# The order of weight loads on SyncE in the second attention of a two-layer block

## What was changed

From the eighth head (number 7) on, SyncE issues a head's query, key and value weights in front of the output weights of two heads back; before, a head's output weights followed its own query, key and value weights. The output weights of heads 5 and 6 so come after the other weights of heads 7 and 8, and those of the last two heads come at the end.

```diff
             k1["sync"](sp, mo["down_done"])
             a1["sync_out"](sp, 4)
-            a1["sync_out"](sp, 5)
-            a1["sync_out"](sp, 6)
             for h in range(7, a1["heads"]):
                 a1["sync"](sp, h)
+                a1["sync_out"](sp, h - 2)
+            for h in range(a1["heads"] - 2, a1["heads"]):
                 a1["sync_out"](sp, h)
```

## What the kernel has to compute

```python
def _mxfp4_matmul(x, codes, scales, block_size=32):
    return x @ (codes * jnp.repeat(scales, block_size, axis=0))
...
q = _mxfp4_matmul(x, wq_codes, wq_scales) + bq      # k, v likewise
q = q.reshape(B, S, NUM_HEADS, HEAD_DIM)
...
scores = jnp.einsum('bqhd,bkhd->bhqk', q, k) / jnp.sqrt(jnp.float32(HEAD_DIM))
attn = jax.nn.softmax(scores, axis=-1)
out = jnp.einsum('bhqk,bkhd->bqhd', attn, v).reshape(B, S, NUM_HEADS * HEAD_DIM)
return _mxfp4_matmul(out, wo_codes, wo_scales) + bo
```

## Where the time went without the edit

| what | value |
|---|---|
| time, median of 3 runs | 208.47 us (208.19 to 208.74) |
| the profiled execution: its own time / span of its slowest core | 209.35 us / 207.6 us (core 1) |
| spans of cores 0 to 7 | 205.4, 207.6, 206.7, 204.5, 206.1, 204.2, 205.2, 207.1 us |
| TensorE busy / VectorE busy, of core 1's span | 92% / 76% |
| chain of waits, whole span | TensorE 71%, VectorE 12%, DMA 6% |
| DMA `a_w_raw`, from issue to landing, core 1 | 4.0 to 10.5 us, median 6.2 us |
| DMA rate in the slices from 124.5 to 160.9 us | 205, 277, 204, 257, 301, 234, 275 GB/s |
| granted TensorE clock in the stretches from 110.5 to 180.0 us | 1.00 |

### Its profile

One profiled execution on the slowest core, in us unless ns is written; L12 is line 12 of the kernel. 1 busy time (PEld: TensorE's weight loads), 2 busy tenths in 40 slices (PEclk: granted clock), 3 DMA queues, 4 the chain that ended last, 5 costly groups with the idle time before them and its releaser, 6 DMA issues.

```text
span 207.6 us, 4171 instructions; the slowest of 8 cores (204.2 to 207.6 us)
## 1 busy us (share of the span) xinstructions
PE 192.0 (92%) x1374; PEld 170.1 (82%) x1374; DVE 157.0 (76%) x386; ACT 110.7 (53%) x367; POOL 113.9 (55%) x126
## 2 busy tenths in 40 slices
PE   7599999989979999999998999999999998899991
PEld 7566666567869899999988989999899997876890
DVE  0267999794378486968678799799899878679854
ACT  2019698967450654173605878857677764145020
POOL 3159776846741758469513575587567782116202
PEclk9799999999999999999999999999999999999998
DMA  6970699500998942956900738968978100000001
GB/s 129 263 198 8 125 238 300 199 3 0 231 253 240 337 139 54 247 162 185 270 0 3 211 84 205 277 204 257 301 234 275 36 5 2 0 0 3 0 0 51
DMA packets 18423, 29.74 MB, mean 143 GB/s; under 512 B 2753, under 2 KB 7394, under 8 KB 18402
## 3 DMA queue, kind: packets, MB, share of 16 engines
q1 hardware_dynamic: 18402, 29.47, 50.5%
HBM read 29.18 MB, written 0.29 MB: 142 GB/s over the span
## 4 chain that ended last, share of the span: by engine, by line
PE 71%; DVE 12%; DMA 6%; issue 4%; POOL 3%; ACT 2%; SPq 1%; POOLq 0%; DVEq 0%
PE scores L92 18%; PE bank L350 5%; PE scores L493 5%; PE bank L1009 5%; PE bank L1406 4%; PE scores L81 3%; DMA a_w_raw<-in_a_w 3%; DMA p_w<-in_a_w 3%; PE bank L756 3%; PE scores L1908 2%; PE scores L1377 2%; PE bank L1396 2%; PE scores L714 2%; PE scores L485 2%; PE scores L1009 2%
## 5 line engine op out<-in xcount | busy, mean ns | idle before, releaser
L425 ACT ACTIVATE a_probs<-scores,a_negmax 128x128 f32<-128x128 f32 x64 | 22.6, 380 | 4.3 <-DVE a_negmax L432 4.3
L188 POOL TENSOR_TENSOR ln_rstd<-ln_var_eps,minus_half 128x1 f32<-128x1 f32 x12 | 6.6, 552 | 31.4 <-DVE ln_var_eps L136 31.4
L1168 POOL TENSOR_TENSOR a_w_lo<-a_w_full,a_w_hi 128x512 fp32r<-128x512 f32 x16 | 21.2, 1325 | 4.5 <-ACT a_w_hi L1158 4.5
L852 POOL TENSOR_TENSOR m_w_lo<-m_w_raw,m_w_hi 128x1024 fp32r<-128x1024 f32 x8 | 19.0, 2377 | 8.2 <-ACT m_w_hi L844 7.7
L1240 POOL TENSOR_TENSOR a_normed<-a_probs,a_recip 128x256 f32<-128x256 f32 x16 | 11.4, 710 | 19.5 <-DVE a_recip L1301 19.4
L415 POOL TENSOR_TENSOR a_scaled<-a_probs,a_factor 128x1024 f32<-128x1024 f32 x8 | 17.5, 2182 | 6.0 <-DVE a_factor L462 6.0
L1261 ACT ACTIVATE a_probs<-scores,a_negmax 128x128 f32<-128x128 f32 x32 | 11.5, 366 | 16.0 <-DVE a_negmax L1290 16.0
L1143 DVE TENSOR_TENSOR a_w_full<-a_w_raw 128x512 f32<-128x512 f32 x16 | 16.3, 1019 | 1.5 <-DMA a_w_raw<-in_a_w 1.5
L1908 PE MATMUL scores<-ones 128*128 128x128 f32 x100 | 14.7, 298 | 1.1 <-DVE ones L2058 1.1
L1908 PEld LDWEIGHTS scores<-ones 128*128 128x128 f32 x100 | 13.6, 211 | 1.5 <-DVE ones L2058 1.1
L350 PE MATMUL bank<-p_xT,p_w 128*128 128x128 f32 x80 | 12.7, 314 | 2.3 <-DMA p_w<-in_a_w 2.3
(11 more groups left out here) (267 smaller groups left out, 621.7 us busy)
## 6 DMA issues: line engine op xcount, KB each, us to landing
a_w_raw<-in_a_w SPq DMA_DIRECT2D x16, 512.0 KB, 6.2
m_w_raw<-in_m_w SPq DMA_DIRECT2D x8, 512.0 KB, 5.9
a_wv_raw<-in_a_wv SPq DMA_DIRECT2D x8, 512.0 KB, 7.1
a_o_raw<-in_a_wo SPq DMA_DIRECT2D x16, 256.0 KB, 4.5
c_toep<-c_rows_dram SPq DMA_DIRECT2D x1, 2048.0 KB, 13.6
m_w_down<-in_m_down SPq DMA_DIRECT2D x8, 256.0 KB, 5.4
p_w<-in_a_w SPq DMA_DIRECT2D x5, 256.0 KB, 6.1
n_wo<-in_a_wo SPq DMA_DIRECT2D x1, 512.0 KB, 4.3
```

The costliest lines, as they stand in the source:

```text
L425: nc.scalar.activation(probs[:, k % 3, r, :], s_all[k % 2][:, r * T:(r + 1) * T], ACT.Exp, bias=negmax[:, k % 2, r:r + 1], accum_out=sums[ ...
L852: nc.gpsimd.tensor_tensor(w_lo[:, e % RING, :, :], w_raw[:, e % RAW, :, :], w_hi[:, e % RING, :, :].bitcast(F32), ALU.subtract).then_inc(w ...
L1168: nc.gpsimd.tensor_tensor(w_lo[:, h % RING, :, :], w_full[:, h % 2, :, :], w_hi[:, h % RING, :, :].bitcast(F32), ALU.subtract).then_inc(wl ...
```

## Timing with the edit

New time over old: 0.9894, so faster.

With the change the kernel takes 206.83 us (median of 11 runs, 206.40 to 207.85). Its ratio to the kernel before is 0.9894, 95% interval 0.9868 to 0.992; the runs of the kernel before that stand in this ratio went from 208.19 to 210.43 us, so the ratio is a little lower than 206.83 / 208.47. The profiled execution took 207.58 us, with spans of 203.6 to 205.8 us on the eight cores (before: 204.2 to 207.6 us).

A forecast was written before the change was run, and what follows sets the result against it. TensorE bounds the second attention at 3.98 us a step while weights arrive; removing stalls of 1.53 and about 0.25 us saves 1.8 us on core 1, and 208.47 − 1.9 gives 206.6 us, between 205.7 and 207.9.

The forecast's parts named there:

- The bound: Second attention: TensorE at full granted clock holds a head's step at 3.98 us; five steps on core 1 lost 1.53 us.
- The sum: Second attention, core 1: 1.53 us of stalls plus about 0.25 us in one later step go, 1.8 us in all.
- From the sum to the time: Whole kernel: core 1's span falls from 207.6 to 205.8 us, the time from 208.47 by 1.9 to 206.6 us.
- The reason for the short lead: SyncE's in-order queue: head 6's output weights, waiting for a buffer, hold head 7's weights until 122.40; later heads repeat it.
- The landing times: Weight transfers on core 1: said to take 4.0 to 10.5 us to land, so the lead is too short.
- nearly the same step as before: SyncE's output loads in the second attention: issued hardly later than before, keeping several steps of lead.
- The way to the other side: Second attention: transfers are the limit and land later, stalls grow by 1 us, to 209.5 us; slower given 0.06.
- draw together: Spans of the cores: those that stall most gain, the fastest (204.2 us) hardly stalls, so they differ less.

## Looking back

### Why the prediction was right, and what it left out

The main cause of the gain: in the second attention VectorE waited for weights that SyncE issued too late, and the change issues them earlier. The lead is the time from the issue of a load to the moment VectorE wants it. On core 1 the query and key weights of head 11 had a lead of 5.7 us before and landed after 6.9 us, so VectorE waited 1.2 us; with the change they had 13.1 us and it did not wait. A core's loss is what the time from its first to its last score product exceeds 55.2 us by, which is what this time takes when no step waits. The change removed all of the loss, 0.4 to 2.6 us by core (mean 1.4 us) over the 16 heads, and the kernel went from 208.47 to 206.83 us, ratio 0.9894 (0.9868 to 0.992).

- The bound. The prediction read a normal step, from one head's score product to the next, of 3.98 us, held by TensorE, and 1.53 us lost in five steps of core 1. After the change these five steps take 5 × 3.98 = 19.90 us. Right.
- The sum. It took 1.8 us from core 1. From its first to its last score product this core took 57.0 us before and 55.2 us after: 1.8 us. Right for this part.
- From the sum to the time there is luck. Core 1's span was to fall to 205.8 us; it fell to 204.3 us, as this core also ran its first score product 1.5 us earlier in the second profile, which the change does not touch. The slowest span is 205.8 us again, but on core 3, which now begins as late as core 1 did before (115.5 us). And 1.9 us were taken from 208.47 us, though the sum gives 1.8 us; no row shows the 0.1 us more. The measured gain is 1.64 us between the medians, and about 2.2 us by the ratio (an estimate, 208.47 × 0.0106), on either side of it.
- The reason for the short lead: an output load waited for its buffer at SyncE and held the weights behind it. Right, and it lies in the later heads: with only head 7 moved forward the ratio was 1.002, and with the rest of the change alone, from head 8 on, 0.991 and no loss on any core. Moving the weights forward by one head in place of two gave 0.989 as well, at a lead of 9.4 us.
- The landing times were read too wide. The prediction set the lead against transfers of 4.0 to 10.5 us; these are all sixteen loads of the kernel on core 1, and the long ones belong to heads 1 to 3, issued before 67 us. The nine loads in question landed in 4.0 to 6.9 us (on all cores 3.7 to 7.8 us). So a lead of 5.5 us, the median before, was too short for some of them only. The conclusion stands, on a much narrower margin.
- What it left out: that the transfers' length can be changed as well as the lead. With the order and the waits of before, but 32 KB instead of 256 KB of output weights for a head (the other rows are left out), these loads landed in at most 5.7 us, the mean loss was 0.2 us in place of 1.4 us, and the ratio 0.9937. VectorE's wait is what a landing exceeds its lead by, and either can be mended; TensorE's step is longer by a part of that wait in most cases (1.18 us of wait for head 11 on core 1, a step of 4.63 instead of 3.98 us).
- With the changed order, but the weights held nearly as long as before (median lead 5.9 us in place of 5.5 us), the waits came back: a mean loss of 0.9 us, at a ratio of 0.9933, whose interval of 0.9889 to 0.9977 doesn't tell how much of the gain was gone.
- The output weights were said to go out in nearly the same step as before. Right: head 7's went out 10.4 us after core 1's first score product both before and after.
- The way to the other side, that the transfers are the limit and land later, came about in part and cost nothing. On core 1 the rate over ten microseconds at the attention's start rose from 165 to 260 GB/s, that of the rest fell from 242 to 210 GB/s, and the median landing of the query and key weights of heads 7 to 15 grew from 5.2 to 6.0 us. With a lead of 13.1 us that no longer counts.
- The cores were said to draw together. Their spans went from 204.2–207.6 to 203.6–205.8 us. What is left comes mostly from elsewhere: the slowest core after the change runs its first score product at 115.5 us, the seven others at 113.3 to 114.4 us.

The Trainium skill, page "DMA: Bandwidth & Descriptors", section "Rules for kernel authors", advises to issue a DMA early, compute, and wait for it late. The traces of this case agree: with 5.7 us of lead VectorE waited 1.18 us for head 11's weights on core 1, with 9.4 or 13.1 us it did not wait.

### What to carry to other kernels

Where one engine issues loads of several kinds in order, look for each load at the time from its issue to its use and set it against the longest landing, not the median, and only against loads of the same stretch. Here query and key weights with a median lead of 5.5 us and landings of up to 7.8 us (median 5.2 us) went with a loss of 1.4 us a core, and leads of 9.1 us and more with landings of up to 8.1 us with none; the 10.5 us of an earlier stretch would have asked for more lead than was needed. A load that waits for its buffer and isn't needed soon should stand behind those that are needed sooner; the timeline of the issuing queue shows such pairs, the wait in front of the one and the other right behind it. The chain of waits put only 6% on DMA, and the stall itself was 2.9 us of VectorE's idle time on core 1, so the steps of the bounding engine are the place to see what is lost.

### What the runs showed of the hardware

In one run a short stall cost more than its length. With the changed order but the weights held nearly as long as before, core 6 lost 3.6 us in one step (7.56 instead of 3.98 us). TensorE's timeline and the windows of that core (length; PE, PEld, DVE, ACT, POOL busy; granted clock; DMA share; GB/s):

```profile
143.35 0.44 PE L1388 MATMUL bank<-ident,a_normed 128*128 128x128 f32 x2 [1.83 <-POOL a_normed L1242]
```
```profile
140.90:142.00 1.10, 0.62 (x6) 0.43 (x4) 0.48 (x1) 0.59 (x1) 0.00 (x0) 1.00 0.79 266
142.00:143.00 1.00, 0.00 (x0) 0.00 (x0) 0.99 (x4) 0.46 (x2) 0.41 (x1) 1.00 0.23 88
143.00:144.00 1.00, 0.65 (x5) 0.65 (x6) 1.00 (x3) 0.00 (x0) 1.00 (x2) 0.88 0.50 88
144.00:145.00 1.00, 1.00 (x6) 1.00 (x6) 1.00 (x4) 0.33 (x2) 1.00 (x2) 0.50 0.77 94
145.00:146.00 1.00, 1.00 (x7) 1.00 (x6) 1.00 (x2) 0.79 (x5) 0.41 (x1) 0.50 1.10 383
146.00:148.00 2.00, 2.00 (x15) 2.00 (x14) 1.48 (x5) 1.67 (x4) 1.55 (x2) 0.71 0.98 266
```

TensorE stood idle for 1.83 us, and from 144 to 146 us it was granted 0.50, the lower level of 1.2 GHz. From 143 to 148 us the granted shares fall short of 1.00 by 0.12 + 0.50 + 0.50 + 2 × 0.29 = 1.7 us, which with the 1.83 us comes to 3.5 of the 3.58 us (an estimate from these rows). In the kernel before, core 7 had an idle time of 1.76 us in a step that lost 2.0 us, and kept 1.00 in the stretches around it (131 to 142 us); so the drop doesn't follow every such stall.

The slowest core of the changed kernel, core 3, begins its attention 1.5 us later than core 1 of the same execution, and its lag is there near the start of the kernel: its first product of L493 begins at 12.2 us, that of core 1 at 9.8 us. Its windows of 5 to 15 us (core 3):

```profile
5.00:10.00 5.00, 3.05 (x20) 2.86 (x19) 1.21 (x4) 0.00 (x0) 0.54 (x1) 0.81 0.89 253
10.00:15.00 5.00, 4.95 (x33) 3.67 (x32) 2.90 (x8) 0.23 (x2) 2.33 (x5) 0.85 0.90 233
```

The clock averages 0.81 and then 0.85, the only core of this execution below 1.00 in these windows. TensorE is busy for 3.05 of the 5 us from 5 to 10; core 1 is busy for 4.14 us there, but core 6 for only 2.57 us, and both have 1.00. Core 1 of the kernel before, which ran its first score product at 115.49 us, had 0.80 and 0.86. So the lower clock and the late start come together on both cores; that the one makes the other wasn't tried, nor why the clock fell on these.
